# Position maps with the ten columns of a piece innermost, in bf16, and their second product on VectorE

**Profile.** How to read it: one execution, slowest core, us unless ns; L and a number is a source line. 1 busy time by engine, 2 the same in 40 slices (tenths; PEclk the granted TensorE clock), 3 DMA queues, 4 the chain that set the end, 5 groups by cost and what they waited for, 6 DMA issues and landing times.

```text
span 898.9 us, 9179 instructions
## 1 busy us (share of the span) xinstructions
PE 522.5 (58%) x2493; PEld 362.8 (40%) x2494; DVE 609.5 (68%) x1602; ACT 234.1 (26%) x522; POOL 578.3 (64%) x608
## 2 busy tenths in 40 slices
PE   7476739536840585736620278703894288888840
PEld 7476724313410234323310145502574276666630
DVE  6999953899953894869910999894568923333317
ACT  2205002041103110231000300411397143333324
POOL 1277777777777777777777777723710667777740
PEclk9755557657665665557555566856785589999985
DMA  7597103232411414123411414121173023323248
GB/s 172 156 355 266 26 25 114 60 94 82 164 26 26 150 26 164 27 45 130 164 26 26 143 27 165 26 104 48 29 247 138 13 80 97 94 91 96 95 131 353
DMA packets 46013, 96.71 MB, mean 108 GB/s; under 512 B 16680, under 2 KB 30201, under 8 KB 44570
## 3 DMA queue, kind: packets, MB, share of 16 engines
q1 hardware_dynamic: 21846, 65.38, 19.9%
q0 software_dynamic: 20384, 29.24, 13.7%
q10 hardware_dynamic: 3748, 1.70, 0.7%
HBM read 52.71 MB, written 44.52 MB: 108 GB/s over the span
## 4 chain that ended last, share of the span: by engine, by line
POOL 51%; issue 21%; DVE 13%; PE 7%; DMA 5%; ACT 2%; POOLq 0%; SPq 0%; DVEq 0%
POOL edge_buf L551 41%; POOL expert_rows L616 5%; POOL zd_rows L566 3%; POOL xn_grad L604 2%; DMA xn_grad<-xn_table,in_row 2%; DVE edge_buf L1486 2%; PE bank L1069 1%; PE bank L1136 1%; DVE stats L1177 1%; PE bank L1146 1%; DVE acc L1741 1%; DVE acc L1744 1%; DVE xT L1667 1%; DVE xT L1671 1%; PE bank L1033 1%
## 5 line engine op out<-in xcount | busy, mean ns | idle before, releaser
L551 POOL DMA_INDIRECT edge_buf<-zu_table,src_i x416 | 394.1, 947 | 126.9 <-issue 126.9
L968 PE MATMUL bank<-wkv,xT 128*125 128x512 f32 x100 | 81.1, 956 | 85.9 <-DVE hbuf L1347 84.8
L1011 PE MATMUL bank<-w_sb,hbuf 128*125 128x256 f32 x100 | 44.3, 588 | 89.4 <-DVE acc L1364 89.4
L1456 DVE TENSOR_TENSOR zd_buf<-bank,edge_buf 128x512 f32<-128x512 f32 (+1 forms) x54 | 33.6, 666 | 82.7 <-DMA edge_buf<-zu_table,src_i 80.7
L1705 DVE TENSOR_TENSOR zd_buf<-bank,hbuf 128x256 f32<-128x256 f32 x56 | 23.8, 425 | 80.0 <-PE bank L1146 80.0
L1486 DVE TENSOR_TENSOR_SCAN edge_buf<-bank,s_last,edge_buf 128x84 f32<-128x84 f32 (+1 forms) x272 | 74.3, 354 | 0.0
L1415 DVE TENSOR_TENSOR_SCAN zd_buf<-bank,z_last,zd_buf 128x84 f32<-128x84 f32 (+1 forms) x256 | 73.3, 366 | 0.0
L616 POOL DMA_INDIRECT expert_rows<-zd_buf,out_row x56 | 57.2, 1021 | 24.6 <-issue 14.6
L968 PEld LDWEIGHTS bank<-wkv,xT 128*125 128x125 f32 x100 | 25.7, 285 | 111.1 <-DVE hbuf L1347 86.1
L604 POOL DMA_INDIRECT xn_grad<-xn_table,in_row x56 | 55.0, 983 | 21.3 <-issue 16.1
L706 ACT ACTIVATE bank<-zd_buf 128x512 f32<-128x512 f32 (+1 forms) x54 | 31.0, 584 | 135.3 <-DVE zd_buf L1456 91.2
(11 more groups left out here) (384 smaller groups left out, 1118.2 us busy)
## 6 DMA issues: line engine op xcount, KB each, us to landing
zd_rows<-hbuf SPq DMA_DIRECT2D x1, 13312.0 KB, 47.0
edge_states<-edge_buf SPq DMA_DIRECT2D x4, 3024.0 KB, 9.9
zd_buf<-zd_rows SPq DMA_DIRECT2D x4, 2688.0 KB, 9.3
edge_buf<-zu_table,src_i POOLq DMA_INDIRECT x416, 2.5
edge_buf<-expert_rows SPq DMA_DIRECT2D x4, 1280.0 KB, 9.8
acc<-in_x SPq DMA_DIRECT2D x5, 560.0 KB
xn_table<-edge_buf SPq DMA_DIRECT2D x5, 560.0 KB
out<-acc SPq DMA_DIRECT2D x5, 560.0 KB
```

The source lines that it names most:

```text
L551: gp.indirect_dma_start(out=slot[c % 2][:, j, 0:KR], out_offset=None, in_=zu_dram, in_offset=bass.IndirectOffsetOnAxis(ap=src_i[:, AT[c] + ...
L968: mm(bank[t % 2][0:P, :], xT[:, c, t * P:(t + 1) * P], wkv[:, c, :], start=c == 0, stop=False)
L1011: mm(y_psum, hT[:, g % 2, m, u * P:(u + 1) * P], w2_sb[:, m, :], start=m == 0, stop=False)
L1456: v.tensor_tensor(zd[:, o:o + w, :], zd_piece[u % 2][0:Q, 0:w * KR].rearrange("p (j f) -> p j f", f=KR), st[:, o - z0:o - z0 + w, 0:KR], A ...
```

**Old kernel.**

| | before |
|---|---|
| time, median of 3 | 899.22 us (898.23 to 899.39) |
| profiled execution, its own time | 900.74 us |
| its span in the trace | 898.9 us |
| busy: TensorE, VectorE, ScalarE, GpSimd | 522.5, 609.5, 234.1, 578.3 us |
| tile maps on VectorE, L1667, five | 7.4 us |
| lane maps on VectorE, L1671, five | 7.4 us |
| products on GpSimd, L598, five | 11.5 us |
| share of the chain that ended last, L1667 and L1671 | 1% and 1% |

**Reference program.**

```python
xn = _layernorm(x)
x = x + gnn(xn, ...) + mix(xn, ...)
tokens = _layernorm(x)
probs = softmax(tokens @ router_w.T)
rw, re = jax.lax.top_k(probs, 2)
rw = rw / jnp.maximum(rw.sum(-1, keepdims=True), 1e-12)
combine = zeros((N, 8)).at[arange(N)[:, None], re].set(rw)
out = tokens
for e in range(8):
    h = gelu(tokens @ w1[e] + b1[e])
    out = out + combine[:, e:e + 1] * (h @ w2[e] + b2[e])
x = x + out
```

**Modification.** The maps of a piece keep the same values and the same places in memory, but their ten columns become the innermost axis: a lane map is now (lane, column) in place of (column, lane), and the tile maps likewise. TensorE therefore reads weights and moving columns with a step of ten bf16 elements. The positions (`lane_b`, `tile_b`), the node numbers (`val`) and two tables with each lane or tile number repeated ten times (`rep_lane`, `rep_tile`) are bf16. GpSimd writes the two tables ahead of the stage, after its last gather of sums, and no longer makes the product with the node number; VectorE makes it behind the lane map.

```diff
-        hot_lane = [xT_bf[0:P, n * PIECE * 128:(n + 1) * PIECE * 128].rearrange("p (m b) -> p m b", b=128) for n in range(2)]
+        hot_lane = [xT_bf[0:P, n * PIECE * 128:(n + 1) * PIECE * 128].rearrange("p (b m) -> p b m", m=PIECE) for n in range(2)]
-        hot_tile = xT_bf[0:P, at:at + M * ST].rearrange("p (m a) -> p m a", a=ST)
+        hot_tile = xT_bf[0:P, at:at + M * ST].rearrange("p (n a m) -> p n a m", a=ST, m=PIECE)
-        hot_val = xT_bf[0:P, at:at + M * 2 * ST].rearrange("p (m v a) -> p m v a", v=2, a=ST)
+        hot_val = xT_bf[0:P, at:at + M * 2 * ST].rearrange("p (n v a m) -> p n v a m", v=2, a=ST, m=PIECE)
+        reps = edge_flat[0:P, T * D + X * 2 * D:T * D + X * 2 * D + PIECE * (128 + ST) // 2].bitcast(BF16)
+        rep_lane = reps[:, 0:128 * PIECE].rearrange("p (b m) -> p b m", m=PIECE)
+        rep_tile = reps[:, 128 * PIECE:(128 + ST) * PIECE].rearrange("p (a m) -> p a m", m=PIECE)
...
-        val = sb("val", [P, M, 1])
+        val = sb("val", [P, 1, M], BF16)
+        lane_b = sb("lane_b", [P, 1, M], BF16)
+        tile_b = sb("tile_b", [P, 1, M], BF16)
...
-            for n in range(M // PIECE):
-                ms = slice(n * PIECE, (n + 1) * PIECE)
-                pool.wait_ge(map_tile, n + 1)
-                gp.tensor_tensor(hot_val[:, ms, 1], hot_tile[:, ms], val[:, ms].to_broadcast([P, PIECE, ST]), ALU.mult).then_inc(map_choice, 1)
+            pool.wait_ge(const_ready, 1)
+            gp.tensor_copy(rep_lane, iota_f[0:P, :].rearrange("p (b a) -> p b a", a=1).to_broadcast([P, 128, PIECE])).then_inc(reps_ready, 1)
+            gp.tensor_copy(rep_tile, tile_start[0:P, 0, :].rearrange("p (b a) -> p b a", a=1).to_broadcast([P, ST, PIECE])).then_inc(reps_ready, 1)
...
-                sc.activation(hot_val[:, ms, 0], hot_tile[:, ms], ACT.Copy, scale=part_i[:, :]).then_inc(map_part, 1)
+                sc.activation(hot_val[:, n, 0], hot_tile[:, n], ACT.Copy, scale=part_i[:, :]).then_inc(map_part, 1)
...
-                last = mm(bank[0][:, 0:2 * ST], hot_lane[m // PIECE % 2][:, m % PIECE, :],
-                          hot_val[:, m].rearrange("p v a -> p (v a)"), start=m == 0, stop=m == M - 1)
+                last = mm(bank[0][:, 0:2 * ST], hot_lane[m // PIECE % 2][:, :, m % PIECE],
+                          hot_val[:, m // PIECE, :, :, m % PIECE].rearrange("p v a -> p (v a)"), start=m == 0, stop=m == M - 1)
...
-            link(v.tensor_tensor(lane[:], lane[:], fixl[:], ALU.add))
-            link(v.tensor_tensor(pos_m[:], pos_m[:], lane[:], ALU.subtract))
+            link(v.tensor_tensor(lane_b[:, 0, :], lane[:, :, 0], fixl[:, :, 0], ALU.add))
+            link(v.tensor_tensor(tile_b[:, 0, :], pos_m[:, :, 0], lane_b[:, 0, :], ALU.subtract))
             dve.wait_ge(logit_done, NP)
+            dve.wait_ge(reps_ready, 2)
             for n in range(M // PIECE):
                 ms = slice(n * PIECE, (n + 1) * PIECE)
-                v.tensor_tensor(hot_tile[:, ms], pos_m[:, ms].to_broadcast([P, PIECE, ST]),
-                                tile_start[0:P].to_broadcast([P, PIECE, ST]), ALU.is_equal).then_inc(map_tile, 1)
+                v.tensor_tensor(hot_tile[:, n], tile_b[:, :, ms].to_broadcast([P, ST, PIECE]), rep_tile, ALU.is_equal).then_inc(map_tile, 1)
                 if n >= 2:
                     dve.wait_ge(map_used, n - 1)
-                v.tensor_tensor(hot_lane[n % 2], lane[:, ms].to_broadcast([P, PIECE, 128]),
-                                iota_f[0:P, :].rearrange("p (a b) -> p a b", a=1).to_broadcast([P, PIECE, 128]), ALU.is_equal).then_inc(map_lane, 1)
+                v.tensor_tensor(hot_lane[n % 2], lane_b[:, :, ms].to_broadcast([P, 128, PIECE]), rep_lane, ALU.is_equal).then_inc(map_lane, 1)
+                dve.wait_ge(map_tile, n + 1)
+                v.tensor_tensor(hot_val[:, n, 1], hot_tile[:, n], val[:, :, ms].to_broadcast([P, ST, PIECE]), ALU.mult).then_inc(map_choice, 1)
```

More of the change, by code:

```diff
@@ L391, in build @@
         map_part, map_choice = sem("map_part"), sem("map_choice")
+        reps_ready = sem("reps_ready")
         xg_in = [sem(f"xg_in{s}") for s in range(RING)]
@@ L1215, in _ @@
             link(v.tensor_copy(tile_start[:, 0, :], tile_i[:]), False)
-            link(v.tensor_copy(val[:, :, 0], val_i[:]), False)
+            link(v.tensor_copy(val[:, 0, :], val_i[:]), False)
             link(v.tensor_scalar(part_i[:], part_row_i[0:P, :], 1.0 / EP, None, ALU.mult), False)
```

**Predicted.** VectorE was taken to bound the map stage: five pieces of 1.74 us take 8.7, so the slots are read at 706.9, 6.2 us saved (2.1 at the slower bf16 pace). Predicted 893.0 us, range 890.5 to 898.0.

**Effect.** Faster: a run takes 0.62% less time than it did.

The changed kernel takes 893.56 us, the median of 20 runs, beside 899.14 us for the kernel before on the same chips; the ratio is 0.9938, 95% interval 0.9925 to 0.995, so 4.5 to 6.7 us less. The prediction said 893.0.

The account below looks back on a forecast made before the run.

Parts of the forecast that it names:

- the stage lies on the path to the end: Position maps to slot read: all in the chain of waits, token gathers hang on it, so what is saved reaches the end.
- VectorE sets the pace before: Position maps before the change: VectorE needs 2.80 us a piece; TensorE needs 1.09 us and then waits.
- VectorE's three operations at 0.46, 0.82 and 0.46 us: Position maps, contiguous bf16 at one-input pace: a piece takes 1.74 us, five 8.7, 6.2 us saved; held likelier than 2.1 saved.
- TensorE's 1.09 us a piece would stay below VectorE's pace: Position maps after the change: TensorE's ten products stay at 1.09 us, below VectorE's 1.74 us a piece.
- a TensorE twice as slow: TensorE's reads in the position maps: a piece twice as long would still save about 4 us.
- the risk: TensorE reading 20 bytes apart: a piece four times as long, 4.4 us, kernel about 906 us; slower given 0.07.
- The tables fall into GpSimd's idle time: Table writes on GpSimd: they fall into its idle time and should cost VectorE little.

**Why the prediction was right, and by which terms it was off.**

The main cause of the gain is that VectorE makes the position maps in little more than half the time once all operands are bf16 with the ten columns of a piece adjacent: 0.82 us for 1280 elements instead of 1.48, and 0.45 for 560 instead of 0.74. With this layout alone and the product left on GpSimd the stage from the first tile map to the reading of the slots took 13.26 us, against 17.26 before and 12.26 with the whole change; with the product moved alone, in the old layout, it took 15.88. So of the 5.00 us the layout brings 4.00 without the move and 3.62 with it, and the move 1.38 or 1.00. The layout's two halves were not run apart: bf16 operands with the lanes still innermost were not tried. A bf16 operation of another stage, with one input repeated innermost as in the old layout (and the other in PSUM), took 6916 ns for 6500 elements, 1.06 ns each, hardly less than the float32 lane map's 1.16, which speaks against a gain from bf16 alone.

- **That the stage lies on the path to the end.** Right. It became 5.00 us shorter in the trace, and the kernel 4.5 to 6.7 us faster (893.56 against 899.14 us).
- **That VectorE sets the pace before.** Right, and GpSimd with it, in turn. A lane map of 1.48 us, a product of GpSimd that ends 0.98 to 0.99 us after it, and the rest of the tile map, about 0.6 us, follow each other, overlapping by some hundredths, and make a turn of 2.98 us from one lane map to the next. A shorter lane map therefore shortens the turn even where GpSimd keeps the product: 2.11 us with the layout alone.
- **VectorE's three operations at 0.46, 0.82 and 0.46 us.** These had been worked out from one-input rows of another stage (0.17 us for 2 elements, 0.43 for 512). Measured: 0.45, 0.82 and 0.44. Operations overlap by some hundredths at their ends, so a piece costs VectorE 1.46 us and not the sum of 1.74. The Trainium skill ("Vector Engine (DVE) Microarchitecture Reference", section 5.1) gives two results a cycle to a two-input operation whose operands are all 16-bit with unit step, and the trace agrees: 1280 elements take 0.82 us, where the old float32 operands took 1.48; behind the 0.17 us of a two-element operation that is 0.51 against 1.02 ns an element.
- **That TensorE's 1.09 us a piece would stay below VectorE's pace.** This step failed. Ten products took 2.09 us, TensorE ran 10.46 us without a gap, and it, not VectorE, sets the pace of the changed stage. The forecast had kept the old 1.09 us for TensorE although its reads were to change, and named a TensorE twice as slow only as a milder form of the risk, at about 4 us saved; the stage in fact lost 5.00. It had put the stage at 11.1 us (from 695.84 to 706.9); it is 12.26. With TensorE reading adjacent elements, in a kernel that sums other elements of the maps and so leaves out the right positions, the stage took 9.63 us: the step of ten elements gives back 2.63 us.
- **Why the forecast time still fits.** By luck in part. The two terms err in opposite directions: 5 × (1.74 − 1.46) = 1.4 us too much for VectorE, and 2.6 us left out for TensorE. What is left, 1.2 us, is about the half width of the measured gain's interval (4.5 to 6.7 us). That 893.0 lies 0.6 us from the measured 893.56 does not show that the account behind it was right.
- **Which operand of TensorE.** The moving columns: with weights read from adjacent elements and columns ten elements apart a piece took 2.06 us, with the weights ten apart and the columns adjacent 1.12, one run each. The granted clock was 0.50 before and after, the 1.2 GHz level, so the clock has no part in it. The Trainium skill ("SBUF — State Buffer", section "Door 1: The DMA port swizzle", note on cachelines) says that the memory is read in lines of 16 bytes and that accesses which go to a new line each time pay. The columns agree: 20 bytes apart they doubled the time, 4 bytes apart they cost nothing. The weights do not: 20 bytes apart, ten loads took 0.92 us against 0.88.
- **GpSimd's hold on VectorE.** In the kernel before, tile maps took 1.66 us beside GpSimd's product and 0.74 without it, and an operation on eight elements took 1.09 us, up to the end of the last product. The hold went with the product; that it alone was not the gain is shown by a kernel with only the product moved to VectorE, where VectorE's own product of 0.73 us took most of it back and the kernel took 897.11 us (ratio 0.9978, 0.9954 to 1.0002).
- **The tables fall into GpSimd's idle time.** Right. They took 1.25 and 1.11 us there, and one addition of VectorE beside them 0.82 us instead of 0.69. The stage began 0.87 us later than before in the one trace of the changed kernel, but in five other kernels that write such tables it began 0.8 to 2.2 us earlier than before, so this is not their cost.

**What to carry to other kernels.**

When a layout is turned so that one engine reads runs, ask what step it leaves to the engine that reads the result, and which of its operands has it: here the weights could be stepped by ten bf16 elements almost for nothing, the moving columns could not. The run need be no longer than the fast engine wants: with two columns adjacent instead of ten VectorE kept its whole gain, TensorE lost nothing, and the stage fell from 12.26 to 9.64 us. An engine that idles before a change (1.09 us of work in 2.8 us) is priced anew when its access changes, before it is called off the path. And the recorded length of an operation that can be held by another engine is not its own work: GpSimd's product became 0.6 us shorter because VectorE's operation before it did.

**What the runs showed of the hardware that was not expected.**

- Moving columns 20 bytes apart double a product of TensorE at the 1.2 GHz level: 2.06 to 2.09 us for ten products with 112 columns, 1.09 when adjacent or 4 bytes apart; steps between were not run. Weights 20 bytes apart cost 0.04 us in ten loads.
- Two-input bf16 operations of VectorE run at the fast pace with inner runs of only two elements: 0.45 us for 560 and 0.82 for 1280, as with runs of ten.
- While GpSimd's two-input product runs, VectorE's next operation waits for its end, fast bf16 or not: a 0.45 us tile map took 1.42, and an operation on eight elements 1.15.
- A two-input operation of VectorE that started before the product was not stretched (lane maps of 0.82 and 1.48 us); the product waited for it. It ended 0.98 to 0.99 us after the float32 lane map and 1.03 to 1.04 us after the bf16 one, so most of the difference between its 2.30 us and its 1.68 to 1.81 us is waiting. This is read from the times of ten products; no run had the product alone.
